# A graph layer on one core: the adjacency stream rebuilt around 24 tile slots, with far row sums on ScalarE and row accumulators kept in PSUM

## The edit

The loop over the blocks is built anew. The blocks loaded first and last and their number of bytes stay as they were, with `BAND` still 4, but:

- The 66 far blocks of the first pass, needed there for the row sums alone, are no longer read as transposed tiles. `far_pieces` reads them from the untransposed matrix, in pieces of 128 rows by up to 2048 columns, and ScalarE sums each piece along its rows with an activation's accumulated output. A row's degree is then the partition sum of its near blocks plus the sum of its pieces plus 1.
- VectorE adds the other 190 blocks. A row's last block arrives in two transfers and is added in four steps of 512 elements to the folded sum. The 1 of the diagonal is added by small matmuls with the identity instead of in the tile.
- There are 24 slots instead of 19. Room comes from `z`, `rs`, `spread` and the reserve for dynamic DMA: x is read into slots, the results are written into two slots of the last phase, `rs` and `spread` lie in `racc`. Seven PSUM banks hold two block rows each, so that rows 2 to 13 stay there until they are complete; only rows 0 and 1 are saved once and taken up again.
- `make_plan` estimates when each load, sum and product is done, and from that fixes the slots and the order of TensorE's products and degrees.
- The scaled identity comes from GpSimd, and the column of d passes through SBUF.

```diff
...
-SLOTS = 19
-BANKS = 6
-DEG_AT = 2
-DEFER_AT = 4
+SLOTS = 24
+BANKS = 7
+AGAIN_ROWS = [2, 3, 4, 5, 6, 7, 8, 9, 10, 0, 1]
+RESTART_BANK = {0: 0, 1: 6}
+EVAC_AT = (6, 6)
 XT_AT = 2
 CH = G // 2
...
+X_SLOTS, SCRATCH_SLOT = (SLOTS - 3, SLOTS - 2), SLOTS - 1
...
+def far_pieces(g):
+
+
+    first, n = g + BAND + 1, G - 1 - BAND - g
+    if n <= 0:
+        return []
+    if n < RB:
+        parts = RB // n if n < 3 else 1
+        return [(k, parts, TS * first, TS * n, 0) for k in range(0, RB, parts)]
+    cuts = -(-n // RB)
+    widths = [n // cuts + (i < n % cuts) for i in range(cuts)]
+    return [(k, 1, TS * (first + sum(widths[:i])), TS * widths[i], i) for k in range(RB) for i in range(cuts)]
...
-    lower, far = list(range(g)), list(range(g + BAND + 1, G))
+    lower, far = list(range(g)), far_pieces(g)
+    lead, far = far[:2], far[2:]
...
+    order = lead + [at[t] if t in at else far.pop(0) for t in range(n)]
+    order += [g] + list(range(g + 1, min(g + BAND + 1, G)))
+    if g == G - 1:
+        order[-2:] = [g, g - 1]
+    return order
...
+    again = [(g, c) for g in AGAIN_ROWS for c in range(g + BAND + 1, G)]
...
+LOAD, TURN, ADD, FOLD, PIECE, PRODUCT, DEGREE, SCALE = 2.49, 2.0, 2.4, 2.0, 2.2, 1.97, 1.3, 3.0
...
+def make_plan(steps):
+
+
+    products, pe_order = [], []
+    free_at = {s: 0.0 for s in range(SLOTS)}
+    for s in (*X_SLOTS, SCRATCH_SLOT):
+        free_at[s] = 100.0
...
+    def pe_step(until):
+
+        ready = [u for u in waiting if u["ready"](now["pe"]) is not None]
...
+        start = max(best[0], now["pe"])
+        degs = [u for u in waiting if u["kind"] == "deg" and u["ready"](start) is not None and u["ready"](start) <= start]
+        u = degs[0] if degs else best[2]
+        waiting.remove(u)
+        pe_order.append(u)
+        if u["kind"] == "deg":
+            now["pe"] = start + DEGREE
+            y_at[u["g"]] = now["pe"] + SCALE
+        else:
...
+            ld = u["load"]
+            free_at[ld["slot"]] = max(now["pe"], ld["sum_end"])
+        return True
...
+    reserved = []
+    for step in steps:
+        ld = step["load"]
+        if step["kind"] in ("again", "xt") and not reserved:
+            for _ in range(2):
+                s = min(free_at, key=lambda q: (free_at[q], q))
+                reserved.append((s, occupant.get(s)))
+                del free_at[s]
+        while min(free_at.values()) > now["load"] - 2 * LOAD and pe_step(min(free_at.values())):
+            pass
+        while min(free_at.values()) == float("inf"):
...
+        s = min(free_at, key=lambda q: (free_at[q], q))
         ld["slot"], ld["before"] = s, occupant.get(s)
...
+        size = 1.0
+        if step["kind"] == "far":
+            size = ld["piece"][1] * ld["piece"][3] / (RB * TS)
+        begin = max(now["load"], free_at[s] + TURN)
+        now["load"] = begin + LOAD * size
+        ld["land"] = now["load"] + 0.3
+        while pe_step(ld["land"] - PRODUCT):
+            pass
+        free_at[s] = float("inf")
+        if step["kind"] == "far":
+            now["act"] = max(now["act"], ld["land"]) + PIECE * size
+            free_at[s] = now["act"]
+        elif step["kind"] == "tile":
+            if step["block"] > 1:
+                now["dve"] = max(now["dve"], ld["land"]) + ADD
...
+            ld["sum_end"] = now["dve"]
+            enqueue_product(ld, False)
+            if step.get("folds"):
+                now["dve"] += FOLD
...
+        ch["bank"] = RESTART_BANK[g] if restarted else g // 2 % BANKS
+        ch["at"] = 0 if restarted else HALF * (g % 2)
+        ch["opens_bank"] = not restarted and g % 2 == 0
...
-        z = sb("z", [P, G * HALF])
         racc = sb("racc", [P, RB, TS])
-        rs = sb("rs", [P, TS])
-        spread = sb("spread", [P, TS])
+        zsave = sb("zsave", [P, TS])
...
+        farpart = sb("farpart", [P, 2, RB, 3])
+        farsum = sb("farsum", [P, 2, RB])
...
+        rs = racc[:, 2]
+        spread = [racc[:, j] for j in range(2)]
+        dcol = [racc[:, 2 + j, 0:HALF] for j in range(2)]
+        xn = pool_t[:, X_SLOTS[0]:X_SLOTS[1] + 1].rearrange("p s r k -> p (s r k)")
+        scratch = pool_t[:, SCRATCH_SLOT]
...
+        m0 = acc[RESTART_BANK[1]]
+        swp = dps[:, HALF:HALF + 6]
...
+        def z_chunk(t):
+            return pool_t[:, z_slots[t // RB][0], t % RB]
...
+                    if before["far"] is not None:
+                        sp.wait_ge(far_done, before["far"])
+                    if before["product"] is not None:
+                        sp.wait_ge(used, before["product"]["m"] + 1)
+                elif ld["slot"] in X_SLOTS or ld["slot"] == SCRATCH_SLOT:
                     sp.wait_ge(x_ready, CH)
...
+                if ld["kind"] == "far":
+                    sp.dma_start(piece(ld), piece_of(adj, ld)).then_inc(slot_in[ld["slot"]], 16)
+                elif ld["kind"] == "xt":
+                    sp.dma_start(tile(ld), xt[ld["half"]]).then_inc(slot_in[ld["slot"]], 16)
+                elif ld["split"] is not None:
+                    src = adjt[ld["g"], ld["c"]]
+                    sp.dma_start(tile(ld)[:, 0:2], src[:, 0:2]).then_inc(slot_in[ld["slot"]], 16)
+                    sp.dma_start(tile(ld)[:, 2:4], src[:, 2:4]).then_inc(split_in, 16)
+                else:
+                    sp.dma_start(tile(ld), adjt[ld["g"], ld["c"]]).then_inc(slot_in[ld["slot"]], 16)
...
+            for f, ch in enumerate(finals):
+                if f >= 2:
+                    pool.wait_ge(d_mm, f - 1)
+                nc.gpsimd.tensor_tensor(spread[f % 2].rearrange("p (k i) -> p k i", i=P),
+                                        ident.unsqueeze(1).to_broadcast([P, RB, P]),
+                                        dinv[:, ch["g"]].unsqueeze(2).to_broadcast([P, RB, P]),
+                                        ALU.mult).then_inc(spread_ready, 1)
...
+                first = u is ch["products"][0]
+                wait_load(pe, ld)
+                if ld["split"] is not None:
+                    wait_rest(pe, ld)
                 pe.wait_ge(y_ready, u["c"] + 1)
...
+                row = acc_row(ch)
+                opens = first and ch["opens_bank"]
...
+                if first and ch["restarted"]:
+                    pe.wait_ge(saved, 1)
+                    for o in finals:
+                        if o["bank"] == ch["bank"] and not o["restarted"]:
+                            pe.wait_ge(z_scaled, o["final"] + 1)
+                    at = HALF * (ch["g"] % 2)
+                    nc.tensor.matmul(row, ident, zsave[:, at:at + HALF], start=True, stop=False)
+                end = u["m"] == ch["end"]
                 for k in range(RB):
+                    if k == 1 and u["g"] == u["c"]:
+                        for q in range(RB):
+                            h, at = q // 2, P * (q % 2)
+                            nc.tensor.matmul(row[F * h:F * (h + 1), at:at + P], y[:, RB * u["c"] + q, :], ident,
+                                             start=False, stop=False)
                     for h in range(2):
-                        mm = nc.tensor.matmul(bank[F * h:F * (h + 1), 0:HALF], y[:, RB * u["c"] + k, :],
+                        mm = nc.tensor.matmul(row[F * h:F * (h + 1), :], y[:, RB * u["c"] + k, :],
                                               tile(ld)[:, k, HALF * h:HALF * (h + 1)],
-                                              start=first and k == 0, stop=last and k == RB - 1)
+                                              start=opens and k == 0, stop=end and k == RB - 1)
                 mm.then_inc(used, 1)
...
+                if step["kind"] == "far":
+                    ld, g = step["load"], step["g"]
+                    wait_load(act, ld)
+                    if g >= 2:
+                        act.wait_ge(far_summed, g - 1)
+                    k, parts, col, width, at = ld["piece"]
+                    for r in range(parts):
+                        last = nc.scalar.activation(piece(ld)[:, r], piece(ld)[:, r], ACT.Copy,
+                                                    accum_out=farpart[:, g % 2, k + r, at:at + 1])
+                    last.then_inc(far_done, 1)
                 g = step["deg"]
-                if g is not None:
+                if g is not None and not far_pieces(g):
                     act.wait_ge(deg_mm, g + 1)
-                    nc.scalar.activation(deg[:, g], dps[:, 0:RB], ACT.Copy).then_inc(deg_ready, 1)
...
+                    nc.scalar.activation(deg[:, g], dps[:, 0:RB], ACT.Identity, bias=ones[:, 0:1]).then_inc(deg_ready, 1)
+                if (step["g"], step["t"]) == EVAC_AT:
+                    act.wait_ge(used, first_main_end + 1)
+                    nc.scalar.activation(zsave[:], acc[0][:], ACT.Copy).then_inc(saved, 1)
+            for f in range(G):
+                act.wait_ge(d_mm, f + 1)
+                if f >= 2:
+                    act.wait_ge(z_scaled, f - 1)
```

(272 more changed lines are left out.)

195 lines of the change are left out of this document (44 added, 151 removed).

## The computation

```python
# x: 8192 x 64, adj: 8192 x 8192, all float32; W: 64 x 64; b, gamma, beta: 64
h = maximum(layernorm(x, axis=-1), 0)        # eps 1e-5
A = adj; A[i, i] += 1
d = rsqrt(A.sum(axis=1))
A = d[:, None] * A * d[None, :]
o = A @ (h @ W + b)
o = (o - o.mean(axis=0)) * rsqrt(o.var(axis=0) + 1e-5) * gamma + beta
out = x + leaky_relu(o, 0.01)
```

## The kernel as it stood

| | |
|---|---|
| median of 3 runs | 876.23 us (874.97 to 876.45) |
| the profiled execution: its own time, its span | 875.32 us, 873.5 us |
| TensorE matmul, weight load | 558.5 us (64%), 356.3 us (41%) |
| VectorE | 664.2 us (76%) |
| ScalarE, GpSimd | 49.5 us, 50.2 us (6% each) |
| mean granted TensorE clock | 0.851 of full speed |
| HBM read, written | 342.07 MB, 2.10 MB: 394 GB/s over the span |
| matmuls of the blocks (L275) | 502.7 us, 4096 of 404 ns |
| sums of the blocks (L441) | 526.2 us in 448 of 1230 ns, 37.8 us in 32 of 1222 ns |

### Profiler output for the unedited kernel

The page is one execution under the profiler, slowest core; times in us unless marked ns, Lnnn a source line. Parts: engine busy times, 40 slices in busy tenths (PEclk is TensorE's granted clock), DMA queues, the critical chain, the costliest instruction groups (busy, mean ns, idle before and its releaser), DMA issues.

```text
span 873.5 us, 10950 instructions
## 1 busy us (share of the span) xinstructions
PE 558.5 (64%) x4416; PEld 356.3 (41%) x4416; DVE 664.2 (76%) x713; ACT 49.5 (6%) x121; POOL 50.2 (6%) x46
## 2 busy tenths in 40 slices
PE   0214441517382838375857767797989799997783
PEld 0213331304251515253534445454656456664441
DVE  3999999999989899998899899999999612101003
ACT  0101100000000000000000000000000023110002
POOL 0112110000100110000010100010001000000000
PEclk9999556658586969695969798988989989999997
DMA  8999949899999999999999999999999999999993
GB/s 332 421 421 423 420 162 424 354 424 371 398 391 397 412 392 420 395 420 364 410 386 423 377 422 392 421 421 421 420 421 422 419 420 421 420 421 421 420 422 152
DMA packets 50690, 344.87 MB, mean 395 GB/s; under 512 B 5969, under 2 KB 8145, under 8 KB 9169
## 3 DMA queue, kind: packets, MB, share of 16 engines
q1 hardware_dynamic: 49872, 343.95, 95.8%
q10 hardware_dynamic: 768, 0.23, 0.1%
HBM read 342.07 MB, written 2.10 MB: 394 GB/s over the span
## 4 chain that ended last, share of the span: by engine, by line
issue 84%; DVE 10%; POOL 4%; DMA 1%; ACTq 1%; POOLq 0%; ACT 0%; DVEq 0%
DVE racc L441 7%; POOL dinv L248 2%; POOL y L252 1%; DMA bet<-beta_dram 1%; DVE z L503 1%; DVE mean L459 1%; DVE var L468 1%; POOL rstd L244 0%; DVE y L479 0%; DVE tiles L473 0%; DVE tiles L431 0%; ACTq L342 0%; DVE mean L460 0%; DVE racc L446 0%; ACTq L338 0%
## 5 line engine op out<-in xcount | busy, mean ns | idle before, releaser
L275 PE MATMUL acc<-tiles,y 128*64 128x256 f32 x4096 | 502.7, 404 | 157.7 <-DMA tiles<-adjt_dram 152.6
L441 DVE TENSOR_TENSOR racc<-tiles,racc 128x1024 f32<-128x1024 f32 x448 | 526.2, 1230 | 29.9 <-DMA tiles<-adjt_dram 20.7
L275 PEld LDWEIGHTS acc<-tiles,y 128*64 128x64 f32 x4096 | 306.3, 145 | 337.0 <-DMA tiles<-adjt_dram 179.0
L409 DVE TENSOR_TENSOR z<-acc,z 128x256 f32<-128x256 f32 x11 | 4.7, 425 | 120.4 <-PE acc L275 120.4
L303 PE MATMUL m<-cst,tiles 128*128 128x128 f32 x32 | 8.9, 433 | 77.7 <-DVE tiles L474 77.7
L321 PE MATMUL dps<-cst,rs 128*128 128x1 f32 x128 | 22.0, 293 | 56.4 <-DVE rs L449 56.4
L248 POOL TENSOR_TENSOR dinv<-deg,power 128x4 f32<-128x4 f32 x16 | 22.9, 1430 | 548.5 <-ACT deg L370 548.5
L321 PEld LDWEIGHTS dps<-cst,rs 128*128 128x128 f32 x128 | 20.7, 245 | 64.6 <-DVE rs L449 58.9
L441 DVE TENSOR_TENSOR racc<-tiles 128x1024 f32<-128x1024 f32 x32 | 37.8, 1222 | 6.0 <-DMA tiles<-adjt_dram 5.4
L303 PEld LDWEIGHTS m<-cst,tiles 128*128 128x128 f32 x32 | 5.7, 216 | 80.6 <-DVE tiles L474 56.7
L413 DVE TENSOR_TENSOR z<-dps,z 128x256 f32<-128x256 f32 x16 | 6.8, 424 | 28.3 <-ACT z L381 27.9
(11 more groups left out here) (30 smaller groups left out, 94.6 us busy)
## 6 DMA issues: line engine op xcount, KB each, us to landing
tiles<-adjt_dram SPq DMA_DIRECT2D x322, 1024.0 KB, 16.0
z<-x_dram SPq DMA_DIRECT2D x1, 2048.0 KB, 10.5
tiles<-xt_dram SPq DMA_DIRECT2D x2, 1024.0 KB, 25.6
out_dram<-z SPq DMA_DIRECT2D x8, 256.0 KB, 2.1
cst<-consts_dram ACTq DMA_DIRECT2D x1, 160.0 KB, 4.3
w<-w_dram ACTq DMA_DIRECT2D x2, 16.0 KB, 6.1
bias<-b_dram ACTq DMA_DIRECT2D x1, 32.0 KB, 6.4
gam<-gamma_dram ACTq DMA_DIRECT2D x2, 0.2 KB, 7.4
```

The lines of the kernel that those rows point to most:

```text
L275: mm = nc.tensor.matmul(bank[F * h:F * (h + 1), 0:HALF], y[:, RB * u["c"] + k, :], tile(ld)[:, k, HALF * h:HALF * (h + 1)], start=first an ...
L441: nc.vector.tensor_tensor(part, tile(ld)[:, 2 * a:2 * a + 2], other[:, 2 * a:2 * a + 2], ALU.add).then_inc(summed, 1)
```

## On the chip

New time over old: 0.9632, so faster.

The changed kernel takes 843.25 us (median, 842.99 to 843.66) where the kernel before took 875.6 us in the same comparison: a ratio of 0.9632, with a 95% interval of 0.9616 to 0.9649. That is 32 us less. The profiled execution has a span of 841.5 us, as against 873.5.

The account below looks back on a forecast made before the run. The prediction took the load stream at 421 GB/s as the bound. The span of 873.5 us minus 35.3 us of pauses gave 838.2 us, 840.9 in the metric; it forecast 841 us, between 832 and 856.

Parts of the forecast that it names:

- The stream is the bound, and the bytes stay: Whole kernel: loads at 421 GB/s set the time, 2.49 us per 1 MB block; only time in which they pause can be won.
- The first pause: From 109 to 131 us: loads fall to 163 GB/s while VectorE is busy for 21.66 of 22 us; 13.5 us lost.
- The later pauses: From 131 to 568 us: loads run at 400 GB/s, VectorE at 93%, four circulating slots; 21.8 us lost, to be won back.
- ScalarE does not pace the stream: Far pieces on ScalarE: 2048 elements cost at most 2.9 us, and blocks for VectorE lie between most of them.
- the bound in the prediction, 2.9 us: Most that a 2048-element piece should cost ScalarE, taken from 512-element activations at 0.72 us each.
- The span would be 838.2 us: Whole profile: the span of 873.5 us minus both pauses, 35.3 us; in the metric 840.9 us.
- The tail: From the last product on, 15.5 us: keeps its steps, with 0.5 us saved.
- The way to a slower kernel: Pieces hold ScalarE and slots, fixed orders add 26 us of pauses, TensorE's clock keeps the old ones: 902 us; slower 0.04.

## Afterwards

### Why the prediction was right, and where its reasons were not

The main cause of the 32 us: the load stream, which sets the time, had pauses, and they are gone. Two resources did it: 24 tile slots instead of 19, and the sums of the far blocks taken off VectorE. Added to the kernel before, two slots alone gave 854.97 us, the far blocks taken off VectorE alone 866.95 us, and both together 840.93 us, where the kernel before takes 875 to 876 us (the last two leave the far blocks' part out of the degrees). Taken from the changed kernel (843.25 us), the slots cost 25 us (868.0 us with 19), and the far sums put back on VectorE cost 17 us (859.9 us).

- **The stream is the bound, and the bytes stay.** Right. From 22 us to the tail the changed kernel moves 419 to 420 GB/s without a pause, and HBM reads are 342.07 MB in both.
- **The first pause (13.5 us, near 110 to 131 us) is VectorE's and goes.** Right. With the far sums on VectorE and all 24 slots it came back at 113 GB/s and 16 us, and the sync engine waited 16.9 us in one piece for VectorE. With the far blocks off VectorE and the old 19 slots it was gone (422 GB/s). Two more slots in the old order only shortened it, to 7.9 us. The granted TensorE clock does not explain it: with those two slots it was 0.50 in this stretch, below the 0.54 of the kernel before, and the pause was shorter. But VectorE is not needed for a pause here: the changed kernel cut to 19 slots, three of which it holds back in the opening stage, lost 7 us with VectorE busy for 4 of 22 us.
- **The later pauses (21.8 us, from 131 to 568 us) have both causes, VectorE's load and the few slots.** The sum was right, since both were removed and the pauses went. But the two do not share the 21.8 us between them, as VectorE's 93% of busy time might suggest. Few slots are enough to make the pauses: of 19, the block rows' products hold 15 until TensorE has used them. In the old order with 19 slots, lowering VectorE's share to 70% (306 of 437 us) left 27 us of pauses, and they also stood in rows 11 and 12, which have no far blocks (402 GB/s). Leaving the share at 93% with 24 slots left 1 us of them (418 of 419 GB/s). VectorE's load makes few slots worse. With two slots added to the old order, the 7 us that were left lay before 250 us, behind waits of 16.4 us for VectorE, and went when the far blocks were taken off it. In the changed kernel cut to 19 slots, putting the far sums back on VectorE raised the later pauses from 19 to 40 us. Why its load counted for so much there and for nothing at 19 slots in the old order, no run shows.
- **ScalarE does not pace the stream.** Right. A piece of 2048 elements took 1.91 us and 0.19 us for its accumulator, below the 2.49 us of its load; the bound in the prediction, 2.9 us, was worked out from short activations and was too high. The Trainium skill, "ScalarE: Activation LUTs", What ACT_TABLE_LOAD costs, puts an activation with immediate scale and bias at 186 ns plus 0.833 ns per element, which makes 1892 ns for 2048; by that rule the trace agrees, with 1906 ns.
- **The span would be 838.2 us.** It was 841.5. The step that was a little off is that the won-back stream runs at 421 GB/s: it ran at 419 to 420 from 22 to 818 us, or 419.4 on average, and 1.6/421 x 796 = 3.0 us are gone that way. The tail gave 0.5 us, as said. The remaining 0.8 us are not accounted for.
- **The way to a slower kernel (902 us, from pieces that occupy ScalarE and fixed orders)** did not come about. No pause followed from either, and the granted clock between 109 and 131 us rose to 0.73. But the margin for the new structure was in its resources: with 19 slots and VectorE's old work it took 907.12 us, 31 us more than the kernel before, and that was not foreseen.

So the rest of the rebuild was not what made it faster. The room for the slots is another matter: 21 fitted beside all the old buffers, with a smaller reserve for dynamic DMA, and the 24 of the changed kernel came with x, the results and the small buffers moved. A slot takes 8 KiB per partition. The Trainium skill, "SBUF — State Buffer", SBUF size: 192, 224, or 256?, gives 224 KiB per partition on this chip and about 208 KiB after the scratch for DMA descriptors. The kernel with 21 slots allocates 21 x 8 + 16 + 16 + 8 + 2 + 2 = 212 KiB in its large buffers alone, so it lies above that second figure and agrees with the first. With 24 slots the same buffers would take 24 x 8 + 44 = 236 KiB, an estimate from these sizes; it lies above both.

What stays open: the kernel before with both resources, 840.93 us, leaves the far blocks' part out of its degrees, since a transposed block can't be summed by an accumulated activation; its time shows what the resources are worth, not a finished kernel. And why the new structure is so much slower than the old one when both are missing was not taken apart.

### What to carry to other kernels

When a stream sets the time, add up its pauses from the GB/s of the windows and ask of each pause separately what the loads waited for. Here a backlog in one engine made one long pause, and held buffers made many short ones. An engine that was 93% busy beside them caused none of them once there were enough buffers, and lightening it alone did not help; with too few buffers it could still double them. So test each resource by itself and both together. Before rebuilding an order, try the cheap half: two more buffers in the old order gave 20 of the 32 us. The two resources added up to more than their parts in the old order (20.5 + 9 as against 35 us), so a test of one alone can undersell it.

### What the runs showed of the hardware

The stream of the changed kernel runs at 419 to 420 GB/s from 22 to 536 us and at 420 behind that; the kernel before with both resources, which loads every far block in one contiguous piece, runs at 421 throughout and ends 2.3 us earlier. The packets under 8 KB are 20896 in the one and 9168 in the other for the same bytes; the pieces of less than 2048 columns and the halves of each row's last block both add to them. That smaller packets cost the 0.5% fits these numbers, but no run here isolated it. The wide row pitch of the pieces is not the whole of it: from 480 to 536 us the stream ran at 419 GB/s too, with no piece among the loads.
